# Reordering the even and odd steps of a fused attention and FP4 feed-forward kernel on all engines

**Profiler page.** One profiled execution on the slowest core, in us unless ns is written; L12 is line 12 of the kernel. 1 busy time (PEld: TensorE's weight loads), 2 busy tenths in 40 slices (PEclk: granted clock), 3 DMA queues, 4 the chain that ended last, 5 costly groups with the idle time before them and its releaser, 6 DMA issues.

```text
span 1595.5 us, 54762 instructions
## 1 busy us (share of the span) xinstructions
PE 1503.1 (94%) x23652; PEld 1401.9 (88%) x23652; DVE 1186.8 (74%) x2322; ACT 649.5 (41%) x1165; POOL 712.8 (45%) x822
## 2 busy tenths in 40 slices
PE   8999999999999999999999999999999999999998
PEld 7899898898888988898888989888899898998898
DVE  8887777677776777767777776777767767676777
ACT  5443343343434333443344343334433343433433
POOL 3333445444444434454344544444453445443453
PEclk9999999999999999999999999999999999999999
DMA  4103232333223332322323223323233232333210
GB/s 160 32 2 108 77 92 74 94 95 91 78 84 94 84 108 66 101 77 86 102 85 84 84 88 91 106 63 97 81 88 105 74 94 75 96 92 94 69 52 18
DMA packets 159359, 133.25 MB, mean 84 GB/s; under 512 B 12944, under 2 KB 150672, under 8 KB 159120
## 3 DMA queue, kind: packets, MB, share of 16 engines
q1 hardware_dynamic: 159120, 129.75, 27.8%
HBM read 68.09 MB, written 61.60 MB: 81 GB/s over the span
## 4 chain that ended last, share of the span: by engine, by line
PE 28%; DVE 21%; POOL 20%; DMA 13%; SPq 8%; issue 5%; ACT 4%; POOLq 0%; DVEq 0%; ACTq 0%
PE bank L582 18%; POOL attnT_lo L1441 6%; DMA attn_away<-probs 6%; DMA hq<-hq_away 5%; POOL qkT L1499 4%; SPq L542 3%; POOL hqT_lo L1453 3%; DVE attn L1782 3%; DVE probs L1787 3%; SPq L525 2%; POOL hq L1429 2%; POOL small L1393 2%; PE bank L715 2%; DVE hq_blocks L1851 2%; PE bank L786 2%
## 5 line engine op out<-in xcount | busy, mean ns | idle before, releaser
L1441 POOL TENSOR_TENSOR attnT_lo<-attn,attnT_hi 128x1024 fp32r<-128x1024 f32 x58 | 141.1, 2432 | 268.0 <-ACT attnT_hi L1169 268.0
L582 PE MATMUL bank<-xT_hi,wqk_hi 128*128 128x256 f32 x1024 | 207.5, 284 | 7.8 <-DVE x L1799 7.7
L1096 ACT ACTIVATE qkT<-bank 128x512 f32<-128x512 f32 x256 | 145.7, 593 | 157.9 <-PE bank L582 114.7
L582 PE MATMUL bank<-xT_hi,wqk_lo 128*128 128x256 f32 x1024 | 203.9, 280 | 0.0
L582 PE MATMUL bank<-xT_lo,wqk_hi 128*128 128x256 f32 x1024 | 203.8, 280 | 0.0
L1499 POOL TENSOR_SCALAR qkT<-qkT 128x512 f32<-128x512 f32 x256 | 162.4, 647 | 79.3 <-ACT qkT L1096 78.9
L582 PEld LDWEIGHTS bank<-xT_hi,wqk_hi 128*128 128x128 f32 x1024 | 157.7, 188 | 11.9 <-DVE x L1799 10.2
L582 PEld LDWEIGHTS bank<-xT_hi,wqk_lo 128*128 128x128 f32 x1024 | 156.9, 188 | 0.0
L1453 POOL TENSOR_TENSOR hqT_lo<-hq,hqT_hi 128x768 fp32r<-128x768 f32 x58 | 110.9, 1912 | 103.0 <-ACT hqT_hi L1184 102.7
L582 PEld LDWEIGHTS bank<-xT_lo,wqk_hi 128*128 128x128 f32 x1024 | 156.7, 188 | 0.0
L1645 DVE SCALAR_TENSOR_TENSOR h_scaled<-h_square,h_scaled 128x704 f32<-128x704 bf16 x62 | 114.8, 1851 | 54.7 <-ACT h_square L1222 54.7
(11 more groups left out here) (219 smaller groups left out, 3916.6 us busy)
## 6 DMA issues: line engine op xcount, KB each, us to landing
attn<-attn_away SPq DMA_DIRECT2D x232, 128.0 KB, 2.9
hq_away<-hq_blocks SPq DMA_DIRECT2D x58, 384.0 KB, 2.7
hq<-hq_away SPq DMA_DIRECT2D x232, 96.0 KB, 2.7
attn_away<-probs SPq DMA_DIRECT2D x58, 256.0 KB, 2.7
attn_away<-probs SPq DMA_DIRECT2D x116, 128.0 KB, 2.7
x_in<-in_L_attn_x SPq DMA_DIRECT2D x32, 256.0 KB, 3.3
out<-out_sb SPq DMA_DIRECT2D x64, 128.0 KB, 1.7
qkT<-in_L_attn_Wq SPq DMA_DIRECT2D x1, 1024.0 KB, 8.6
```

The lines of the kernel that those rows point to most:

```text
L582: at = pe.matmul(dst, lhs_at(kt), rhs_at(kt), start=first and kt == 0, stop=last and kt == k_tiles - 1)
L1096: act.activation(flat(qkT[:, 2 * m:2 * m + 2, :]), bank[bank_of["qk", c, n]][:], ACT.Relu).then_inc(qk_relu, 1)
L1441: pool.tensor_tensor(by_raw_attn(attnT_lo), attn_raw, by_raw_attn(attnT_hi).bitcast(F32), ALU.subtract).then_inc(attnT_ready, 2)
```

**Old kernel.**

| what | value |
|---|---|
| median of 3 runs | 1601.23 us (1600.4 to 1601.98) |
| profiled execution, its own time | 1597.19 us |
| its span in the trace | 1595.5 us |
| granted TensorE clock, mean | 0.999 |
| PE (TensorE matmul) busy | 1503.1 us, 94% |
| PEld (TensorE weight load) busy | 1401.9 us, 88% |
| DVE (VectorE) busy | 1186.8 us, 74% |
| POOL (GpSimd) busy | 712.8 us, 45% |
| ACT (ScalarE) busy | 649.5 us, 41% |

**Computes.**

```python
def attn(x):                                  # 16 heads of 64
    q = relu(heads(x @ Wq)) + 0.001
    k = relu(heads(x @ Wk)) + 0.001
    v = heads(x @ Wv)
    context = cumsum(einsum('bhnd,bhne->bhnde', k, v), axis=2)     # causal linear attention
    D_inv = 1.0 / einsum('bhnd,bhnd->bhn', cumsum(k, axis=2), q)
    a = einsum('bhnd,bhnde,bhn->bhne', q, context, D_inv)
    return merge(a) @ Wo + bo

def fp4_linear(x, w):     # both rounded to FP4 in blocks of 16 with a scale, and scaled back
    return einsum('bsk,nk->bsn', fp4(x), fp4(w))

x = x + attn(layernorm(x))
h = silu(fp4_linear(layernorm(x), w_gate)) * fp4_linear(layernorm(x), w_up)     # 704 wide
out = x + fp4_linear(h, w_down)
```

**Modification.** It acts from step 4 on, up to step 61; all eight-bank turns are dealt anew.

- The output product (`project_out`) of every chunk is made one step later. Before, that was so for even chunks alone. In an even step it stands behind the attention products; in an odd step it stands between the first four and the last of the query and key projections, with the transposition of `xq` behind it.
- The down product of an odd chunk is made one step later, ahead of the gate and up products of an odd step, so that an odd step holds two down products, and an even step none.
- VectorE, ScalarE, GpSimd and SyncE have one order for even and one for odd steps. Among other things, VectorE's layer norm statistics of the next input (`ln1_begin`) come between the two halves of the gating, GpSimd's `rstd_1` comes ahead of the fifth `add_eps` of the odd step, ScalarE's `normalize_x` comes ahead of the last two `relu_qk`, and GpSimd's low part of an odd chunk's attention (`low_sent_attn`) moves from the odd step to the front of the even one.
- Layer norm tiles and scales that are now used closer together have waits of their own.

```diff
@@ TensorE
+                turned_late = g >= WARM and c % 2 == 1
...
-                if gated:
+                if gated and not turned_late:
                     turn_xq(b, c, g - 2)
                 project_v(b, c, u + 1, c % 2)
...
-                if is_late(g - 1):
+                if is_late(g - 1) and c % 2 == 0:
                     project_out(*divmod(g - 1, CHUNKS), g - 1)
...
                 for n in range(2):
                     if project:
                         project_qk(b, c, u + 1, 2 * n + (c == 1 and n == 0), 2 * n + 2)
+                    if turned_late and n == 0:
+                        if is_late(g - 1):
+                            project_out(*divmod(g - 1, CHUNKS), g - 1)
+                        turn_xq(b, c, g - 2)
                 turn_weights(jobs_at(g, "project"))
+                if down_step(g - 4) == g:
+                    down(*divmod(g - 1, CHUNKS), g - 4)
...
-                if downed:
+                if downed and down_step(g - 3) == g:
                     down(b, c, g - 3)
@@ what is late
         def is_late(n):
-            return n in SENT_ATTN and n % 2 == 0
+            return n in SENT_ATTN and n != END - 1
+
+        def down_step(n):
+            return n + 3 + (n in LATE_HQ)          # LATE_HQ = range(1, END - 4, 2)
@@ GpSimd (the order before is that of step, with its branches)
+            def even_step(b, c):
+                low_sent_attn(g - 1)               # in step 4: rstd_2, scale_h, scale_x
+                scale_h(g - 3)
+                rstd_2(g - 1)
+                add_bias(u + 1, 1 - c // 2)
+
+            def odd_step(b, c):
+                if is_late(g - 2):
+                    scale_x(g - 2)
+                low_sent_attn(g - 1)
+                low_sent_hq(g - 4)
+                add_eps(u + 1, 0)
+                scale_h(g - 3)
+                rstd_2(g - 1)
+                add_eps(u + 1, 1)
+                add_eps(u + 1, 2)
+                add_eps(u + 1, 3)
+                scale_x(g - 1)
+                if exists(u + 2, ALL_HALVES):
+                    rstd_1(u + 2)
+                add_eps(u + 1, 4)
+                low_sent_hq(g - 3)
+                add_eps(u + 1, 5)
+                add_eps(u + 1, 6)
+                add_eps(u + 1, 7)
@@ VectorE
+            def even_step(b, c):
+                low_x(c, u + 1)
+                if c:
+                    add_late(g)
+                mask(g, 0)
+                mask(g, 1)
+                low_xq(g - 2)
+                round_h(g - 3)
+                add_early(g)
+                normalize(g, 0)
+                normalize(g, 1)
+                block_attn(g)
+                block_hq(g - 3)
+                add_x(g - 1)
+                variance(g - 1)
+                gated_by_silu(g - 2, 0)
+                gated_by_silu(g - 2, 1)
+
+            def odd_step(b, c):
+                add_late(g)
+                for n in range(2 if c < CHUNKS - 1 else 4):
+                    mask(g, n)
+                if is_late(g - 2):
+                    begin_x(g - 2)
+                begin_h(g - 3)
+                if c < CHUNKS - 1:
+                    add_early(g)
+                if is_late(g - 2):
+                    end_x(g - 2)
+                round_h(g - 3)
+                normalize(g, 0)
+                normalize(g, 1)
+                add_x(g - 1)
+                variance(g - 1)
+                low_xq(g - 2)
+                block_hq(g - 3)
+                block_attn(g)
+                begin_x(g - 1)
+                residual(g - 4)
+                end_x(g - 1)
+                gated_by_silu(g - 2, 0)
+                ln1_begin(u + 2, c // 2)           # and ln1_var_of(u + 2)
+                gated_by_silu(g - 2, 1)
+                begin_h(g - 2)
+                residual(g - 3)
@@ ScalarE, odd step
+                evacuate_v(c, u + 1, 1, 1 - c // 2, part=(0,))
...
+                high_sent_attn(g - 1)
+                square_h(g - 3)
+                high_sent_hq(g - 4)
+                relu_qk(c, u + 1, 0)
+                relu_qk(c, u + 1, 1)
+                high_xq(g - 2)
+                relu_qk(c, u + 1, 2)
+                normalize_x2(g - 1)
+                relu_qk(c, u + 1, 3)
+                square_x(g - 1)
+                silu_of(g - 2, 0)
+                silu_of(g - 2, 1)
+                relu_qk(c, u + 1, 4)
+                high_sent_hq(g - 3)
+                relu_qk(c, u + 1, 5)
+                normalize_x(u + 2, c // 2)
+                relu_qk(c, u + 1, 6)
+                relu_qk(c, u + 1, 7)
+                high_sent_attn(g)
@@ order of the PSUM banks in a step
-            keys += [("av", c, n) for n in range(4)]
-            for n in range(2):
-                keys += [("qk", c, 2 * n), ("qk", c, 2 * n + 1)] * odd + [("hq", c, n)]
-            for n in range(2):
-                keys += [("gate_up", c, 2 * n), ("gate_up", c, 2 * n + 1), ("attn", c, n)]
-            keys += [("qk", c, n) for n in range(4, PAIRS) if odd] + [("down", c, 0), ("wo", c, 0)]
+            keys += [("av", c, n) for n in range(4)] + [("wo", (c - 1) % CHUNKS, 0)]
+            keys += [("qk", c, n) for n in range(4) if odd] + [("down", (c - 1) % CHUNKS, 0)] * odd
+            keys += [("gate_up", c, n) for n in range(4)]
+            keys += [("qk", c, n) for n in range(4, PAIRS) if odd] + [("down", c, 0)] * odd
```

More of the change, by code:

```diff
@@ L91, in build_program @@
     SENT_ATTN = range(CHUNKS, END)
+    WARM = CHUNKS
+    LATE_HQ = range(1, END - 4, 2)
     assert (CHUNKS, UNITS, KD, KI, KF, PAIRS, FPAD - FFN) == (4, 2, 2, 8, 6, 8, P // 2)
@@ L297, in build_program @@
         bank_of = {**in_turn(first, 8), **in_turn(spread, 8), **end_banks}
+        bank_of.update({(name, c, n): bank_of["av", c, n] for name in ("attn", "hq") for c in range(CHUNKS)
+                        for n in range(2)})
         def key_rows(pair, late):
@@ L549, in step @@
                 if c % 2 == 0:
+                    if exists(g - 4, END - 4):
+                        store(g - 4)
+                    if g in SENT_ATTN:
+                        send_attn(g)
+                        fetch_attn(g)
+                    if g - 3 in SENT_HQ:
+                        send_hq(g - 3)
+                        fetch_hq(g - 3)
+                else:
                     if g - 3 in SENT_HQ:
@@ L555, in step @@
                         fetch_attn(g)
[L556 to L570, removed]
+                    if exists(g - 4, END - 4):
+                        store(g - 4)
+            run_steps(step)
+            for n in range(END - 4, ALL_CHUNKS):
+                store(n)
             for k in range(2):
@@ L1084, in flat, with evacuate_v @@
                 return t.rearrange("p j t -> p (j t)")
-            def evacuate_v(c, u, t, par, first=0):
-                for n in range(2):
+            def evacuate_v(c, u, t, par, first=0, part=range(2)):
+                for n in part:
                     act.wait_ge(v_projected, 4 * u + 2 * t + n + 1)
@@ L1254, in step @@
                     square_weights(7)
-                if normed and g != 2 and not is_late(g - 1):
+                if normed and g != 2:
                     square_x(g - 1)
@@ L1281, in step @@
                         silu_of(g - 2, half)
[L1282 to L1285, removed]
+                    high_attn(g, half)
                 if g == 2:
@@ L1307, in step @@
                 high_ffn_weights(jobs_at(g, "end"))
-            run_steps(step)
+            def even_step(b, c):
+                g, u = CHUNKS * b + c, UNITS * b + c // 2
+                high_x(c, u + 1)
+                if g > WARM:
+                    square_h(g - 3)
+                for n in range(2):
+                    keys_to_tokens(b, c, n)
+                high_xq(g - 2)
+                evacuate_v(c, u + 1, 0, 1 - c // 2)
+                if not is_late(g - 1):
+                    normalize_x2(g - 1)
+                    square_x(g - 1)
+                silu_of(g - 2, 0)
+                if is_late(g - 1):
+                    normalize_x2(g - 1)
+                silu_of(g - 2, 1)
+            def odd_step(b, c):
+                g, u = CHUNKS * b + c, UNITS * b + c // 2
+                if c < CHUNKS - 1:
+                    for n in range(2):
+                        keys_to_tokens(b, c, n)
+                evacuate_v(c, u + 1, 1, 1 - c // 2, part=(0,))
+                if is_late(g - 2) and c == 1:
+                    square_x(g - 2)
+                evacuate_v(c, u + 1, 1, 1 - c // 2, part=(1,))
+                high_sent_attn(g - 1)
+                if is_late(g - 2) and c == 3:
+                    square_x(g - 2)
+                square_h(g - 3)
+                high_sent_hq(g - 4)
+                if c == 1:
+                    act.wait_ge(av_done, 2 * (g + 1))
+                relu_qk(c, u + 1, 0)
+                relu_qk(c, u + 1, 1)
+                high_xq(g - 2)
+                relu_qk(c, u + 1, 2)
+                normalize_x2(g - 1)
```

(52 more changed lines are left out.)

70 lines of the change are left out of this document (34 added, 36 removed).

**Estimate beforehand.** The prediction took TensorE to bound the kernel where the change acts. Its terms, 31.5 + 10 - 8 = 33.5 us less, gave 1568 us, with a range from 1545 to 1599 us.

**After the run.** New time over old: 0.9728, so faster.

| what | before | after |
|---|---|---|
| median | 1600.82 us | 1555.62 us (1554.92 to 1560.12) |
| ratio to before, 95% interval | | 0.9728 (0.9703 to 0.9752) |
| span of the profiled execution | 1595.5 us | 1553.7 us |
| PE busy | 1503.1 us (94%) | 1500.2 us (97%) |
| span less PE busy | 92.4 us | 53.5 us |

The kernel is 45 us faster. TensorE does the same 23652 matmuls; of the 41.8 us that the span lost, 38.9 us are idle time of PE.

The account below looks back on a forecast made before the run.

Parts of the forecast that it names:

- PE bounds the kernel, and the gaps are all there is to win: In the changed steps TensorE is the bound, and closing its gaps can win at most about 84 us.
- the 31.5 us behind the normalized input go: At the next input's transposition in 29 even steps, TensorE's wait for ScalarE's normalized input should go: 31.5 us less.
- half of the 21.3 us behind the projection's banks and the state go, 10 us: Of TensorE's waits behind the query and key banks (10.7 us) and the state (10.6 us), about half goes: 10 us less.
- 8 us of new short waits come: Odd steps, with two down products, two HBM round trips and denser VectorE work, add about 8 us of short waits.
- The sum: Over the whole kernel, 31.5 + 10 - 8 = 33.5 us less, giving 1568 us.
- the longer odd order might hold the gating banks for over 2 us a pair: VectorE's odd order delays gating in 29 step pairs: 58 us more against 42 less, 1617 us; chance of slower 0.18.

**Why the prediction was right, and where its reasons were not.**

The main cause of the 45 us: TensorE bounds the kernel, and its idle time fell from 92.4 to 53.5 us. By far the largest part is the wait for the normalized next input at the start of each even step, 31.5 us before and 1.1 us after. This wait goes in every kernel here in which GpSimd makes the layer norm's power ahead of the low part of the odd chunk's attention: to 1.3 us with just these two swapped in the kernel before, to 1.1 us with the odd chunk's output product put back into its old place, to 0.5 us with its down product put back. What needed the rest of the change is that the time fell with it. The low part and the output product that needs it left the crowded end of the odd step, and so did the odd chunk's down product. With only the down product late the kernel took 1581.4 us, with only the output product late 1625.2 us, with both 1555.6 us, and the kernel before, with neither, 1600.8 us. (The two in between have the new banks and the early layer norm as well.)

Point by point:

- **That PE bounds the kernel, and the gaps are all there is to win.** Right. The gaps were put at 84 us over the changed steps, and 38.9 us of PE's idle time went. VectorE's busy time fell by 55 us, from 1186.8 to 1131.7 us; that did not set the time, as PE was busy for 1500.2 us.
- **That the 31.5 us behind the normalized input go.** Right in size (30.4 us) and in its reason, that the layer norm's power stood behind the attention's low part on GpSimd. That so many us of time go with it does not follow from this reason. Swapping just these two in the old order took the wait away as well, and the kernel got slower: 1612.2 us, a ratio of 1.0073. The low part was itself due next, for the output product right behind the down product. TensorE then waited 16.6 us behind it, 8.5 us behind the addition of epsilon that came after it on GpSimd, and 10.8 us more behind the state. What counts is that this work is no longer due there. With the layer norm of the kernel after put back to its late places, but the output product still in the next step, the kernel took 1564.3 us: coming early is worth 8.7 us.
- **That half of the 21.3 us behind the projection's banks and the state go, 10 us.** Mis-sized in both rows. All of the 10.7 us behind the banks went, and the 10.6 us behind the state grew to 14.9 us, so 6.4 us went on balance. The step that failed is that VectorE, once free of the hidden tile's block transposition, would make the state earlier. It did come to the input's low part earlier: in the third step of a sequence, the time from ScalarE's high part to VectorE's cast of the low part fell from 1.91 to 0.76 us (medians). But the cast, which now ran beside GpSimd's low part of the attention, took 1.41 us in place of 0.29 us. And ScalarE, with the attention's high part ahead of the transposed input, waited for its transfer and came up to 2.76 us late. In all, the sum into the state began 2.82 us behind the transposition, against 2.76 us before. At one such turn the input was transposed at 736.42 us, ScalarE took it up at 737.82 us, the cast began at 739.16 us and took 1.41 us, the state's sum began at 740.49 us, and TensorE lost 2.10 us. With ScalarE's two operations in the other order both delays were gone and the kernel took 1530.7 us. The order of an engine's stream decides here, not its load: ScalarE is busy for 41% of the span. The Trainium skill states it in "Perfetto Trace Analysis", section "Tensor Engine Instruction (MATMUL, LD_WEIGHTS)": ScalarE, VectorE and GpSimd are strict first-in, first-out queues. This trace agrees: for 1.40 us the finished transposition lay behind the attention's high part, which could begin only at 736.86 us, when its transfer had landed.
- **That 8 us of new short waits come.** Near in size, but not for the reason given, an odd step with two down products and two round trips. Of the 7.5 us that look like it, 4.1 us behind `attnT_lo` are two waits in the first 90 us; the 3.4 us behind `attn` are twelve waits of the transposition of `xq`. The loss that did recur was the slow cast, for which the prediction had no term.
- **The sum.** It forecast 33.5 us less, and 45.2 us were measured, 11.7 us more. The range held, but in part as errors set each other off. The sum had no term for what else went: 7.7 us behind the output product's sum in a shared bank, 4.0 us of gaps ahead of the products with the state that the profile puts down to no releaser (5.8 us before, 1.8 us after), and 2.9 us of PE's busy time.
- **That the longer odd order might hold the gating banks for over 2 us a pair.** It didn't happen: no wait of PE behind the gated product is among the rows of the kernel after.

The banks' own part is small in the old order. Dealt anew there, with GpSimd's swap, they removed the two bank waits (10.7 and 8.1 us), and the time stayed (1614.4 against 1612.2 us). TensorE waited 36.6 us at the attention's low part instead of 16.6 us. What the deal is worth in the new order was not measured.

What the down product's move does has two parts. Put back alone, it cost 70 us (1625.2 us). With the block transposition moved on VectorE that kernel took 1618.9 us, and with the transfer behind the input on ScalarE too 1552.3 us, 22 us above the 1530.7 us of the kernel with the late down product and the same order on ScalarE. So 22 of the 70 us are the down product's by itself. The other 48 us hang on the orders of VectorE and ScalarE, since what they hold up costs more in that kernel; how much is each one's is not shown, as ScalarE's edit was not made there without VectorE's. Which wait makes up the 26 us that the output product costs in its old place is not shown either: there, the transposition of `xq` waited 11.2 us and a product 10.2 us, and PE was idle for 76.2 us in all.

**What to carry to other kernels.**

In a step loop whose engines each have a fixed order, a wait of the bounding engine tells only which chain ended last. Before its releaser is moved ahead, look at what is then moved back, and when that is due: here the swap of two operations took 31.5 us of waits away and cost 12 us. What helps is to move work, with the product that needs it, over the crowded boundary. Then look at every engine's first operation behind the boundary: none should stand behind one that waits for a transfer. And look at what now runs at the same time: an operation whose own duration grew, as the cast did here, is found by its line's median in both kernels, and not among the waits.

**What the runs showed of the hardware.**

A gap of TensorE of 2 to 3 us can cost more than itself. In the kernel with the down product put back, a gap of 2.87 us was followed by a stretch of five us at a granted clock of 0.50. Eleven of its fourteen gaps of 2.87 to 3.67 us behind the state were followed by such a stretch, three were not, and PE's busy time for the same matmuls was 1535.8 us, against 1500.2 us in the kernel after. The Trainium skill, "TensorE: Matmul & The Clock Gate", Part 1, says that the array runs at 1.2 or 2.4 GHz and falls to the lower level when it has idled; the trace agrees in those eleven cases, at the one shown with 0.50 behind the gap and 1.00 five us later. When the order of VectorE was changed in that kernel, and then that of ScalarE as well, the gaps behind the state went from 3.5 us at the longest to 1.4 us, and PE's busy time from 1527.1 to 1496.6 us. In the kernel after, ScalarE's edit gained 6.4 us of PE's busy time beside 20.6 us of idle time. About 3 us of that may be the clock: that kernel had one stretch at 0.66 behind a gap of 3.45 us at 179 us and one at 0.78 behind a gap of 1.89 us at 1398 us, and the kernel with the edit had none from 100 us on.

A cast on VectorE can be held up by an operation of GpSimd with which it shares no data. The cast of the input's low part, 128x256 in SBUF, took 0.29 us when no GpSimd operation ran. In the kernel after, 28 of 32 ran beside GpSimd's low part of the attention and took 0.71 to 1.47 us; so did 28 of 32 in the kernel with the down product put back, 0.83 to 1.36 us. Over five kernels, the 145 casts that took longer than 0.32 us all began while a GpSimd operation ran, and ended 0.15 to 0.16 us behind it. That the one holds up the other is read from this timing; no run took GpSimd's operation away alone. Not every operation of VectorE is affected: two masks took 1.28 us in all both beside the low part (at 726.72 us in the kernel with ScalarE's edit) and without it (at 741.10 us in the kernel after).
